# Router ranks from one triangle of comparisons, dot products ahead of the layer norm, x1 kept doubled

### Which function is being tuned?

```python
def layer(x):                                   # x: 2 x 512 x 256, float32
    x = _layernorm(x + attention(x))            # 16 heads, causal, latent size 128, projection
    return _layernorm(x + ffn(x))

def ffn(hidden_states):                         # b=2, s=512, d=256, K=256
    scores = einsum('bsd,d->bs', hidden_states, router_weight) + router_bias[0]
    top_scores, indices = jax.lax.top_k(scores, K)
    weights = jax.nn.sigmoid(top_scores)
    selected = take_along_axis(hidden_states, indices[:, :, None], axis=1)
    h = jax.nn.gelu(einsum('bkd,df->bkf', selected, w1) + b1)      # f = 1024
    processed = einsum('bkf,fd->bkd', h, w2) + b2
    weighted = processed * weights[:, :, None]
    return flat(hidden_states).at[flat_idx].add(weighted)
```

### What does the change do?

A rank is now made from the comparisons on and above the diagonal of tiles alone: one instruction for each tile row compares, masks the own tile's lower triangle (`later`) and sums its row (`won`); the rank is the column sum of the comparisons plus `behind - won`, where `behind` is the number of later tokens. In batch 1 the comparison reads the turned scores in PSUM, with no copy, and the addition that makes the rank is on VectorE in place of ScalarE's copy. The router's dot products are taken from x1 less its mean, before the layer norm is applied, and scaled afterwards. The variance is multiplied by 0.25, so that the layer norm's application leaves x1 doubled; GpSimd's doubling (`double_x1`) goes, and the gathered rows are halved as they are split. TensorE takes batch 1's rank columns between the halves of `net_out(0, 1)`.

```diff
@@ tiles @@
-        earlier = sb("earlier", [P, P], BF16)
+        later = sb("later", [P, SEQ], BF16)
+        behind = sb("behind", [P, TILES])
...
-        ties = sb("ties", [P, TILES, P], BF16)
+        won = sb("won", [P, BATCH, TILES])
+        lost = sb("lost", [P, BATCH, TILES])
+        dots_scaled = sb("dots_scaled", [P, BATCH, TILES])
@@ TensorE @@
             def rank_cols(b, dst):
-                pe.wait_ge(compared[b], 3 * TILES - 1)
+                pe.wait_ge(compared[b], TILES)
                 for j in range(TILES):
-                    for i in range(TILES):
-                        pe.matmul(dst[:, j:j + 1], beats[:, i, j * P:(j + 1) * P], ones_bf[:, 0:1],
-                                  start=(i == 0), stop=False)
-                    last = pe.matmul(dst[:, j:j + 1], ties[:, j, :], ones_bf[:, 0:1], start=False, stop=True)
+                    for i in range(j + 1):
+                        last = pe.matmul(dst[:, j:j + 1], beats[:, i, j * P:(j + 1) * P], ones_bf[:, 0:1],
+                                         start=(i == 0), stop=(i == j))
                 last.then_inc(rank_ready[b], 1)
...
             net_out(0, 0, range(4, FCH))
-            net_out(0, 1)
-            pe.wait_ge(score_row_done[1], 1)
-            rank_cols(1, ps_t0)
-            rank_rows(1, ps_t1)
+            net_out(0, 1, range(0, 4))
+            rank_cols(1, ps_t1)
+            net_out(0, 1, range(4, FCH))
+            rank_rows(1, ps_t0)
             gather(1)
@@ ScalarE @@
             def row_of_scores(b, src):
                 act.wait_ge(score_turned[b], 1)
-                if b:
-                    act.wait_ge(compared[0], 3 * TILES - 1)
-                act.copy(score_row[:, :], src[:, :]).then_inc(score_row_done[b], 1)
+                if b == 0:
+                    act.copy(score_row[:, :], src[:, :]).then_inc(score_row_done[b], 1)
...
-            def col_of_ranks(b, src):
-                act.wait_ge(rank_ready[b], 1)
...
-                act.copy(rank[:, :], src[:, 0:TILES]).then_inc(rank_done[b], 1)
...
             def chosen(b):
                 for c in range(CH):
                     act.wait_ge(gathered[b], c + 1)
-                    act.copy(xs_hi[:, b, c, :], chosen_bank(c)).then_inc(xs_hi_done[b], 1)
+                    act.mul(xs_hi[:, b, c, :], chosen_bank(c), 0.5).then_inc(xs_hi_done[b], 1)
...
             net_high(0, 0)
-            col_of_ranks(1, ps_t0)
-            row_of_ranks(1, ps_t1)
             net_high(0, 1)
+            row_of_ranks(1, ps_t0)
@@ VectorE @@
             def period(at):
+                if at.fixed - 1 == AT_RANK:
+                    ranks(0, ps_t1)
...
                 if at.fixed == AT_APPLY:
+                    router_dots(0, 0)
+                if at.fixed == AT_SCORE:
                     layernorm_apply(0, 0, 0)
-                if at.fixed == AT_SCORE:
-                    router_dots(0, 0)
...
-                dve.tensor_scalar(ve[:, k, t], mv[:, k, t, 1], EPS, None, ALU.add).then_inc(var_done[b], 1)
+                if which:
+                    dve.tensor_scalar(ve[:, k, t], mv[:, k, t, 1], EPS, None, ALU.add).then_inc(var_done[b], 1)
+                else:
+                    dve.tensor_scalar(ve[:, k, t], mv[:, k, t, 1], EPS, 0.25, ALU.add, ALU.mult).then_inc(var_done[b], 1)
...
             def router_dots(b, half):
...
-                    dve.scalar_tensor_tensor(sel[:, b * TILES + j, :], x1[:, b * TILES + j, :], 1.0,
-                                             rw_all[:, :], ALU.mult, ALU.mult,
+                    dve.scalar_tensor_tensor(sel[:, b * TILES + j, :], x1[:, b * TILES + j, :], mv[:, b, j, 0:1],
+                                             rw_all[:, :], ALU.subtract, ALU.mult,
                                              accum_out=dots[:, b, j:j + 1]).then_inc(dots_done[b], 1)
             def router_scores(b):
                 dve.wait_ge(dots_done[b], TILES)
-                dve.tensor_scalar(score[:, b, :], dots[:, b, :], rb_all[:, 0:1], None, ALU.add).then_inc(score_done[b], 1)
+                dve.wait_ge(rstd_done[b], 2)
+                dve.tensor_tensor(dots_scaled[:, b, :], dots[:, b, :], rstd[:, b, :],
+                                  ALU.mult).then_inc(dots_scaled_done[b], 1)
+                dve.wait_ge(dots_scaled_done[b], 1)
+                dve.tensor_scalar(score[:, b, :], dots_scaled[:, b, :], 0.5, rb_all[:, 0:1],
+                                  ALU.mult, ALU.add).then_inc(score_done[b], 1)
             def compare(b, tiles):
-                dve.wait_ge(score_row_done[b], 1)
                 if b:
+                    dve.wait_ge(score_turned[b], 1)
                     dve.wait_ge(rank_ready[0], 1)
+                else:
+                    dve.wait_ge(score_row_done[b], 1)
+                row = ps_t0 if b else score_row
                 for t in tiles:
-                    mine, own = score[:, b, t:t + 1], (t + 1) * P
-                    dve.tensor_scalar(beats[:, t, 0:own], score_row[:, 0:own], mine, None,
-                                      ALU.is_lt).then_inc(compared[b], 1)
-                    if own < SEQ:
-                        dve.tensor_scalar(beats[:, t, own:], score_row[:, own:], mine, None,
-                                          ALU.is_le).then_inc(compared[b], 1)
-                    dve.scalar_tensor_tensor(ties[:, t, :], score_row[:, t * P:own], mine, earlier[:, :],
-                                             ALU.is_equal, ALU.mult).then_inc(compared[b], 1)
+                    dve.scalar_tensor_tensor(beats[:, t, t * P:], row[:, t * P:], score[:, b, t:t + 1],
+                                             later[:, 0:SEQ - t * P], ALU.is_le, ALU.mult,
+                                             accum_out=won[:, b, t:t + 1]).then_inc(compared[b], 1)
+            def losses(b):
+                dve.wait_ge(compared[b], TILES)
+                dve.tensor_tensor(lost[:, b, :], behind[:, :], won[:, b, :], ALU.subtract).then_inc(lost_done[b], 1)
+            def ranks(b, src):
...
+                dve.tensor_tensor(rank[:, :], src[:, 0:TILES], lost[:, b, :], ALU.add).then_inc(rank_done[b], 1)
...
             for half in range(2):
-                layernorm_apply(1, 0, half)
                 router_dots(1, half)
             router_scores(1)
+            for half in range(2):
+                layernorm_apply(1, 0, half)
             compare(1, range(TILES))
+            losses(1)
             net_low(0, 0)
+            ranks(1, ps_t1)
             select(1, range(TILES))
@@ GpSimd @@
-                if at.fixed == AT_SELECT_T:
-                    double_x1(0)
...
-            def double_x1(b):
...
-                pool.tensor_tensor(x1_of(b), x1_of(b), x1_of(b), ALU.add).then_inc(x1_doubled[b], 1)
...
-            double_x1(1)
```

More of the change, by code:

```diff
@@ L154, in mk_layer_kernel @@
             sems(n) for n in ("stats_done", "aggr_done", "var_done", "rstd_done", "ln_done"))
-        dots_done, score_done, score_turned, score_row_done = (
-            sems(n) for n in ("dots_done", "score_done", "score_turned", "score_row_done"))
+        dots_done, dots_scaled_done, score_done, score_turned, score_row_done = (
+            sems(n) for n in ("dots_done", "dots_scaled_done", "score_done", "score_turned", "score_row_done"))
+        lost_done = sems("lost_done")
         compared, rank_row_ready, rank_ready, rank_row_done, rank_done = (
@@ L160, in mk_layer_kernel @@
             sems(n) for n in ("sel_done", "selT_done", "tanh_done", "weight_done"))
-        x1_hi_done, x1_split, x1_doubled = sems("x1_hi_done"), sems("x1_split"), sems("x1_doubled")
+        x1_hi_done, x1_split = sems("x1_hi_done"), sems("x1_split")
         gathered, xs_hi_done, xs_split = sems("gathered"), sems("xs_hi_done"), sems("xs_split")
@@ L264, in mk_layer_kernel @@
         WAKING, AWAKE = 6, 3
-        CONSTS = 6
+        CONSTS = 7
         AT_OUT = HEADS + 1
@@ L730, in period @@
                     row_of_scores(0, ps_t1)
-                if at.fixed - 1 == AT_RANK:
-                    col_of_ranks(0, ps_t1)
                 if at.fixed - 1 == AT_SELECT:
@@ L780, in row_of_ranks @@
                 act.copy(rank_row[:, :], src[:, :]).then_inc(rank_row_done[b], 1)
-            def col_of_ranks(b, src):
-                act.wait_ge(rank_ready[b], 1)
-                if b:
-                    act.wait_ge(sel_done[0], TILES)
-                    act.wait_ge(rank_row_ready[0], 1)
-                act.copy(rank[:, :], src[:, 0:TILES]).then_inc(rank_done[b], 1)
             def gelu(b, f):
@@ L976, in late_piece @@
                 if at.fixed == AT_APPLY:
+                    router_dots(0, 1)
+                if at.fixed == AT_SCORE:
                     layernorm_apply(0, 0, 1)
-                if at.fixed == AT_SCORE:
-                    router_dots(0, 1)
                 if at.fixed == AT_COMPARE:
@@ L983, in late_piece @@
                     compare(0, (3,))
+                    losses(0)
```

(34 more changed lines are left out.)

### What did one profiled run look like?

One profiled execution on the slowest core, in us unless ns is written; L12 is line 12 of the kernel. 1 busy time (PEld: TensorE's weight loads), 2 busy tenths in 40 slices (PEclk: granted clock), 3 DMA queues, 4 the chain that ended last, 5 costly groups with the idle time before them and its releaser, 6 DMA issues.

```text
span 319.7 us, 6333 instructions
## 1 busy us (share of the span) xinstructions
PE 293.6 (92%) x1962; PEld 264.0 (83%) x1962; DVE 252.6 (79%) x698; ACT 212.1 (66%) x585; POOL 150.7 (47%) x202
## 2 busy tenths in 40 slices
PE   8987999999999999999997899899699999985991
PEld 4766999999999998898896798788589999875991
DVE  2688887888778888888888888877978886688484
ACT  2686777777777776777674677686457778541532
POOL 4695444443333555555548555079553221473011
PEclk9999999999999999999999999999799999998998
DMA  6591111111111111111102101011100000000013
GB/s 189 99 321 36 34 36 33 37 45 33 33 37 44 33 33 35 33 37 33 33 2 66 36 25 30 13 33 37 33 16 18 18 2 0 3 0 2 0 33 100
DMA packets 17739, 13.44 MB, mean 42 GB/s; under 512 B 1433, under 2 KB 17458, under 8 KB 17714
## 3 DMA queue, kind: packets, MB, share of 16 engines
q1 hardware_dynamic: 17714, 13.13, 14.0%
HBM read 12.07 MB, written 1.05 MB: 41 GB/s over the span
## 4 chain that ended last, share of the span: by engine, by line
PE 76%; DVE 11%; issue 5%; ACT 5%; SPq 1%; DMA 1%; POOLq 0%; DVEq 0%; ACTq 0%
PE bank L358 14%; PE bank L360 14%; PE bank L359 14%; PE bank L457 10%; PE ps_out L358 5%; PE ps_out L359 5%; PE ps_out L360 5%; PE bank L507 2%; PE bank L437 2%; DVE probs L891 1%; ACT probs L714 1%; DVE beats L1050 1%; DVE probs L941 1%; DVE ties L1055 1%; ACT pT_hi L721 1%
## 5 line engine op out<-in xcount | busy, mean ns | idle before, releaser
L714 ACT ACTIVATE probs<-probs,negmax 128x512 f32<-128x512 f32 (+3 forms) x128 | 72.5, 574 | 10.2 <-DVE negmax L891 8.7
L721 ACT CAST pT_hi<-bank 128x512 fp32r<-128x512 f32 (+2 forms) x96 | 43.6, 488 | 45.8 <-PE bank L457 45.8
L1158 POOL TENSOR_TENSOR wd_hi<-wd_raw,zero 128x256 fp32r<-128x256 f32 x32 | 23.7, 740 | 86.2 <-PE bank L360 79.7
L891 DVE CUSTOM_DVE_ANT_0 probs<-bank,mask_row 128x512 f32<-128x512 f32 (+3 forms) x128 | 58.9, 480 | 0.6 <-PE bank L360 0.6
L898 DVE TENSOR_TENSOR pT_lo<-bank,pT_hi 128x512 fp32r<-128x512 f32 (+2 forms) x96 | 52.8, 551 | 7.4 <-ACT pT_hi L721 7.2
L457 PE MATMUL bank<-ident,probs 128*128 128x128 f32 x320 | 46.4, 276 | 11.4 <-issue 11.0
L457 PEld LDWEIGHTS bank<-ident,probs 128*128 128x128 f32 x320 | 37.8, 141 | 20.2 <-issue 14.2
L941 DVE TENSOR_SCALAR probs<-probs,rinv 128x384 f32<-128x384 f32 (+2 forms) x96 | 51.4, 589 | 0.8
L358 PE MATMUL ps_out<-wp_hi,yT_hi 128*128 128x256 f32 x128 | 38.6, 302 | 0.1
L358 PE MATMUL bank<-kT_hi,qT_hi 128*128 128x512 f32 (+2 forms) x96 | 37.8, 394 | 0.2 <-DVE qT_lo L845 0.2
L360 PE MATMUL ps_out<-wp_hi,yT_lo 128*128 128x256 f32 x128 | 36.1, 282 | 0.0
(11 more groups left out here) (146 smaller groups left out, 769.4 us busy)
## 6 DMA issues: line engine op xcount, KB each, us to landing
wd_raw<-in_L_attn_W_d SPq DMA_DIRECT2D x32, 128.0 KB, 2.2
wp_raw<-in_L_attn_W_proj SPq DMA_DIRECT2D x32, 128.0 KB, 2.1
wf_raw<-in_L_ffn_w SPq DMA_DIRECT2D x2, 1024.0 KB, 6.4
x_nat<-in_L_attn_x SPq DMA_DIRECT2D x4, 256.0 KB, 2.9
out<-x SPq DMA_DIRECT2D x3, 256.0 KB, 3.1
out<-x SPq DMA_DIRECT2D x2, 128.0 KB, 1.9
wlat_raw<-in_L_attn_W_lat SPq DMA_DIRECT2D x1, 128.0 KB, 3.5
bproj_all<-in_L_attn_b_proj SPq DMA_DIRECT2D x1, 128.0 KB, 3.6
```

The source lines that it names most:

```text
L714: act.activation(p_tile(s, j), p_tile(s, j), ACT.Exp, bias=negmax[:, s, j:j + 1], scale=-1.0, accum_out=sums[:, s, j:j + 1]).then_inc(exp_ ...
L721: act.copy(pT_hi[:, turns[n][3]], turns[n][2]).then_inc(pt_hi_done, 1)
L891: dve.tensor_tensor_reduce(p_tile(s, j), score_bank[j], mask_row[:, (TILES - 1 - j) * P:], -SCALE, -MASKED, ALU.add, ALU.min, accum_out=ne ...
L1158: pool.tensor_tensor(hi, src, nothing, ALU.add).then_inc(hi_done, 1)
```

### How long did it take before?

| what | value |
|---|---|
| time, median of 3 runs | 320.69 us (320.29 to 321.52) |
| profiled execution, its span | 319.7 us |
| PE busy | 293.6 us (92%) |
| DVE busy | 252.6 us (79%) |
| ACT busy | 212.1 us (66%) |
| POOL busy | 150.7 us (47%) |
| chain of waits, share of PE, DVE, issue, ACT | 76%, 11%, 5%, 5% |
| granted PE clock in 228.80 to 236.40 us | 0.79 |
| granted PE clock in 251.60 to 259.20 us | 1.00 |
| PE bank L358 to L360, 128x256, batch 1's hidden layer, one start to the next | 0.12 us |
| PE bank L545/L547, 128x256, batch 1's gather, one start to the next | 0.21 us |

### What happened to the run time?

The edit saved 3.0% of the run time.

The changed kernel takes 310.17 us (median of 4 runs, 310.11 to 310.82), the kernel before 320.49 us (median of 4, 318.75 to 321.52): ratio 0.9701, 95% interval 0.9662 to 0.974.

A forecast was written before the change was run, and what follows sets the result against it. TensorE was taken to bound nearly the whole kernel, waiting for VectorE in two places on the path to the end. 320.7 - 6.5 - 3.5 - 0.5 gave about 310.2 us, range 306.0 to 315.5.

The forecast's parts named there:

- Batch 1 after the attention: TensorE's waits for batch 1's scores, comparisons and rank copy, 5.0 us, go almost whole; with the clock kept, 6.5 us less.
- The clock, forecast at 1.8 us: After the attention, TensorE without a pause keeps its clock through four transposes and 16 gather matmuls, together about 1.8 us.
- The four comparisons: After the attention, four comparisons straight from PSUM take some 1.8 us, or about 3 if GpSimd's split of x1 holds them up.
- The doubling in the attention: In the last of batch 0's periods, about 3.5 us go without GpSimd's doubling, from TensorE's pause and its slow clock.
- the stretching: Batch 0's doubling stretches three VectorE normalisations to 3.46 us, about 2 more than they need, while TensorE idles 2.73 us.
- the clock gave back 1.55: Behind the pause in batch 0's last period the granted clock is 0.79, worth another 1.8 us.
- seven transposes of 1.49 us beside 0.76: In batch 0's last period, TensorE does seven transposes in 1.49 us in place of 0.76.
- Fewer comparisons in batch 0's periods: In batch 0's periods, fewer comparisons give perhaps 0.5 us.
- The way to the other side: Masked comparisons behind GpSimd's splits in both batches, longer periods from moved dots, lost clock: about 323 us; chance of slower 0.02.

### Why was the prediction right, and where its terms were off?

The forecast was 310.2 us with a range of 306.0 to 315.5; measured were 310.17 us against 320.49. The cause was named rightly. The kernel was bound by TensorE, which stood still twice for VectorE: 2.73 us in period 27 of the attention, where the normalisations came late (VectorE scaling the probabilities by one over their sums), and 3.39 us for batch 1's rank, besides 1.40 us for its scores. VectorE was late because several of its instructions stood behind GpSimd's, and each of the two long pauses was followed by TensorE at a low clock. The change removed the doubling from GpSimd, cut eleven comparisons to four (the triangle), read batch 1's from PSUM, and put the scores ahead of the layer norm's application. Of the 11.3 us between the profiled executions 6.6 went after the attention, 2.9 in the two periods around the first pause and 1.1 in the ten before; 0.7 went ahead of anything that the change touches. That the forecast agrees to 0.03 us is luck: it had 0.6 us too much for the doubling and 0.6 too little for batch 0's comparisons.

**Batch 1 after the attention: 6.5 us forecast, 6.6 measured.** The waits of 1.40, 3.39 and 0.25 us became 0, 0.40 and 0, together 4.6 us less. The clock, forecast at 1.8 us, is 1.4: with TensorE kept busy by matmuls on zeros in the old kernel's two pauses this stretch fell from 52.75 to 51.31 us. The other 0.5 us was not traced further. Two things carry the waits. The four comparisons took 1.9 us where eleven took 6.8; the forecast had 1.8, or 3 if GpSimd held them up, and it did not, though its splits (which make the low halves of the operands) ran beside them. With the eleven put back into the changed kernel they took 4.1 us, TensorE waited 2.58 us, its clock fell to 0.50 over 3 us, the stretch took 49.80 us and the kernel 315.6. That is no better than with the doubling's removal alone in the old kernel (49.64 us), so without the triangle the new order, the reading from PSUM and the earlier place of the rank columns bring nothing together. The order of scores and application is worth about 1 us: with it undone the wait of 1.4 us came back and the stretch grew from 46.16 to 47.13 us. The reading from PSUM was not undone alone, so its own share of the time is not measured.

**The doubling in the attention: 3.5 us forecast, 2.9 measured.** The mis-sized term is the stretching, "about 2 more than they need": the normalisations went from 3.46 to 2.43 us, since GpSimd's splits of the weights still hold them up, and a pause of 1.64 us stays. The period got 1.31 us shorter, and the clock gave back 1.55, where the forecast had 1.8. The forecast also set seven transposes of 1.49 us beside 0.76; at the full clock the same seven took 0.95 us.

**The share of the doubling depends on the rest, which the sum did not show.** The forecast gave these 3.5 us to the doubling's removal. In the old kernel that is right: with it alone removed the kernel took 315.0 us, 5.4 less, and the profiled periods 26 to 28 took 3.2 us less, the stretch after the attention 3.1. But with the doubling put back into the changed kernel the time is 311.4 us, only 1.2 more, and nothing of that is in the pause. The period before it had become 0.64 us shorter (8.54 to 7.90 us; 8.51 with the square comparisons put back), VectorE came to the normalisations earlier, and the doubling began 2.31 us after their start in place of 1.44: 0.05 us before the last one was done, behind which TensorE no longer waited. Holding the doubling back by 0.42 us in the old kernel, all else equal, took the pause to 1.09 us and gave 317.7 us in place of 320.3.

The parts do not add. Undone one at a time in the changed kernel, the doubling's removal is worth 1.2 us and the triangle 5.4, and yet the removal alone brought 5.4 of the 10.3 us in the old kernel. In the attention either the removal alone (pause 1.09 us) or all the rest of the change (1.66 us) takes the pause down to where the clock stays up. For the rank it hangs on more: the removal alone left 1.68 us with the full clock, all the rest of the change 0.40 us, and the changed kernel with the eleven comparisons 2.58 us with a low clock. The triangle alone was not put into the old kernel, so its worth there is open.

**Fewer comparisons in batch 0's periods: 0.5 us forecast, 1.1 measured** (83.51 to 82.40 us). With the square put back the stretch took 83.36 us, so nearly all of it is the comparisons'. Some of it is given back: VectorE now comes to period 27's normalisations early enough to meet three of GpSimd's splits in place of two (they take 2.43 us, where with the square put back they take 1.82), and periods 26 to 28 take 18.24 us where they took 17.90.

**The way to the other side** was that masked comparisons of two tensors would stand behind GpSimd, and that the moved dot products would lengthen periods until the clock falls. In batch 1 the comparisons read the scores from PSUM and were not held up. This case's rows show the difference: a plain comparison of 256 columns took 1.39 us from SBUF and 0.47 from PSUM, each beside the same GpSimd split, although undisturbed the SBUF one is the quicker of the two (0.41 us at 384 columns, where the PSUM one took 0.60). The Trainium skill, page "SBUF — State Buffer", section "Who interferes with whom", says that VectorE's second pair of ports is GpSimd's only one and is held for a whole instruction, by whoever comes first, and that a VectorE instruction with at most one SBUF input, outside the two-port modes, does not contend. The trace agrees at both ends: the PSUM comparisons were not held up, and the sum of four columns with two SBUF inputs took 0.70 us beside the split and 0.16 alone. In batch 0 the masked comparisons read both tensors from SBUF, and what spared them was where they fell: three met no GpSimd instruction, and the fourth began 0.02 us ahead of a split, so that the split took 1.17 us in place of 0.73 and the comparison its 0.59:

```profile
197.01 0.59 DVE L1060 SCALAR_TENSOR_TENSOR beats<-score_row,score,later 128x384 bf16<-128x384 f32 x1
...
197.03 1.17 POOL L1182 TENSOR_TENSOR wp_lo<-wp_raw,wp_hi 128x256 fp32r<-128x256 f32 x1
```

The moved dot products did lengthen one period, by 0.38 us (9.72 to 10.10), and shortened the next by 0.20; the pause there grew from 1.52 to 1.62 us, and the clock stayed at 1.00.

**The clock.** From one profiled execution of each kernel, the pause of TensorE and the granted clock in 3 to 4 us behind it: 3.39 us, 0.57 (and 0.58 with only the attention's doubling held back); 2.73 us, 0.57; 2.58 us, 0.50; 1.68, 1.66, 1.64, 1.09 and 0.40 us, 1.00. No run has a pause between 1.68 and 2.58 us. 0.50 is the lower of the two levels, 1.2 in place of 2.4 GHz, and a 256-column matmul then starts every 0.21 us in place of 0.12. With the two long pauses filled by matmuls on zeros VectorE was as late as before, the clock stayed at 1.00 and the kernel took 317.5 us, so the low clock came from standing still. The Trainium skill, page "TensorE: Matmul & The Clock Gate", section "What's actually happening", describes a gate that passes half or all of the clock's pulses by how busy TensorE has been; the two levels here agree.

### What carries over to other kernels?

Where TensorE waits for VectorE, ask which GpSimd instruction starts just ahead of the one it waits for: moving that by a fraction of a microsecond can be worth nearly as much as removing it, and reading an operand from PSUM can take VectorE out of the contention. A long pause is paid twice, once as the wait and once as slow matmuls behind it, so two changes that each shorten the same pause do not add, and one of them alone may bring most of the gain. Before a change is credited with a gain, undo it in the finished kernel as well as trying it alone in the old one.

### What was not expected of the hardware?

A GpSimd instruction of 1.9 us cost the old kernel 2.6 us more where it began ahead of VectorE's last normalisation than where it was held back by 0.42 us; held back it cost about 0.3 us. VectorE's smallest instructions are not spared: sums and scalings of 128x4 took 0.56 to 0.74 us beside GpSimd and 0.15 to 0.23 alone. Ten and thirteen matmuls on zeros, which add 2.3 and 3.0 us of work to the bounding engine, made the kernel faster, 317.5 us in place of 320.4.
